# Cross-attention and gated MLP in one kernel: a new order of work in the first ten steps

**Trace summary.** How to read it: one execution, slowest core, us unless ns; L and a number is a source line. 1 busy time by engine, 2 the same in 40 slices (tenths; PEclk the granted TensorE clock), 3 DMA queues, 4 the chain that set the end, 5 groups by cost and what they waited for, 6 DMA issues and landing times.

```text
span 1227.7 us, 18526 instructions
## 1 busy us (share of the span) xinstructions
PE 1175.5 (96%) x5875; PEld 586.4 (48%) x5952; DVE 860.5 (70%) x1418; ACT 609.4 (50%) x1058; POOL 290.4 (24%) x405
## 2 busy tenths in 40 slices
PE   2778999999999999999999999999999999999998
PEld 1333545445454544545455454545545454454543
DVE  5777867777676777767777776777777677775532
ACT  1446364564545555454554645555464545545322
POOL 2245222232121222212122222212222122221100
PEclk9878999999999999999999999999999999999999
DMA  8977725445263543526344362535436253450000
GB/s 241 231 175 105 198 83 165 112 127 165 87 175 98 150 128 119 167 76 176 114 147 120 115 186 75 176 92 153 135 100 194 84 167 96 125 160 36 1 35 34
DMA packets 100161, 157.22 MB, mean 128 GB/s; under 512 B 15841, under 2 KB 27105, under 8 KB 99937
## 3 DMA queue, kind: packets, MB, share of 16 engines
q1 hardware_dynamic: 96800, 152.89, 42.5%
q0 software_dynamic: 3264, 3.15, 3.0%
HBM read 97.78 MB, written 50.33 MB: 121 GB/s over the span
## 4 chain that ended last, share of the span: by engine, by line
PE 92%; DMA 2%; DVE 2%; SPq 2%; issue 1%; ACT 1%; POOL 0%; ACTq 0%; DVEq 0%
PE bank L675 18%; PE bank L651 18%; PE bank L659 17%; PE bank L623 14%; PE bank L600 5%; PE bank L588 5%; PE bank L567 5%; PE bank L604 5%; PE bank L528 2%; DMA kraw<-in_ctx_turned 1%; PE bank L635 1%; DMA hi_scratch<-xT_hi 1%; PE bank L575 1%; SPq L206 0%; SPq L214 0%
## 5 line engine op out<-in xcount | busy, mean ns | idle before, releaser
L445 ACT ACTIVATE gate<-bank 128x512 bf16<-128x512 f32 x256 | 152.0, 594 | 236.3 <-PE bank L651 234.9
L651 PE MATMUL bank<-xqT,wg 128*128 128x512 bf16 x990 | 257.1, 381 | 1.8
L659 PE MATMUL bank<-xqT,wg 128*128 128x512 bf16 x981 | 255.9, 379 | 1.5
L803 DVE TENSOR_REDUCE negmax<-bank 128x4 f32<-128x512 f32 x256 | 174.5, 690 | 115.4 <-PE bank L567 115.1
L675 PE MATMUL bank<-wl,act_raw 128*128 128x512 fp8e4 x1024 | 250.7, 381 | 0.0
L853 DVE TENSOR_TENSOR act_raw<-bank,gate 128x512 fp8e4<-128x512 f32 x256 | 174.6, 683 | 36.3 <-PE bank L659 28.6
L411 ACT ACTIVATE probs<-bank 128x512 f32<-128x512 f32 x256 | 139.9, 591 | 117.1 <-PE bank L588 116.5
L659 PEld LDWEIGHTS bank<-xqT,wg 128*128 128x128 fp8e4 x1024 | 99.0, 98 | 122.2 <-DVE act_raw L853 4.7
L322 POOL TENSOR_TENSOR attn_lo<-attn,attn_hi 128x512 fp32r<-128x512 f32 x64 | 81.7, 1277 | 306.3 <-ACT attn_hi L425 306.3
L675 PEld LDWEIGHTS bank<-wl,act_raw 128*128 128x128 fp8e4 x1024 | 86.5, 98 | 121.1 <-issue 37.9
L567 PE MATMUL bank<-kbd,xT_hi 128*128 128x512 f32 x256 | 132.7, 522 | 9.4 <-ACT xqT L438 3.9
(11 more groups left out here) (54 smaller groups left out, 1377.4 us busy)
## 6 DMA issues: line engine op xcount, KB each, us to landing
qT<-hi_scratch SPq DMA_DIRECT2D x128, 256.0 KB, 4.0
x_t<-in_x SPq DMA_DIRECT2D x64, 256.0 KB, 2.9
hi_scratch<-xT_hi SPq DMA_DIRECT2D x64, 256.0 KB, 2.0
lo_scratch<-xT_lo SPq DMA_DIRECT2D x64, 256.0 KB, 2.4
kbd<-kT SPq DMA_DIRECT2D x256, 64.0 KB, 2.9
qT<-lo_scratch SPq DMA_DIRECT2D x64, 256.0 KB, 3.3
out<-out_t SPq DMA_DIRECT2D x64, 256.0 KB, 2.1
kraw<-in_ctx_turned SPq DMA_DIRECT2D x192, 64.0 KB, 2.5
```

The lines of the kernel that those rows point to most:

```text
L445: nc.scalar.activation(gate[t % 2][:], g_bank[t % 2][:], ACT.Gelu_apprx_tanh).then_inc(gelu_done, 1)
L651: mm = nc.tensor.matmul(g_bank[m % 2][:], wg8[:, m // 2, 0, c, m % 2 * P:(m % 2 + 1) * P], xqT[q % 2][:, c, :], start=(c == 0), stop=(c == ...
L659: mm = nc.tensor.matmul(f_bank[m % 2][:], wg8[:, m // 2, 1, c, m % 2 * P:(m % 2 + 1) * P], xqT[q % 2][:, c, :], start=(c == 0), stop=(c == ...
L803: nc.vector.tensor_reduce(negmax[s % 2][:].rearrange("p (j g) -> p g j", j=J)[:, g, :], b[:].rearrange("p (j t) -> p j t", j=J), AX.X, ALU ...
```

**Starting point.**

| | before |
|---|---|
| median of three runs | 1232.21 us (1225.27 to 1232.76) |
| the profiled execution: its time / its span | 1229.52 us / 1227.7 us |
| granted clock, mean | 0.986 |
| TensorE matmuls busy | 1175.5 us (96%) |
| TensorE weight loads busy | 586.4 us (48%) |
| VectorE busy | 860.5 us (70%) |
| ScalarE busy | 609.4 us (50%) |
| GpSimd busy | 290.4 us (24%) |
| DMA | 157.22 MB, mean 128 GB/s |
| chain that ended last, by engine | PE 92%, DMA 2%, DVE 2%, SP queue 2% |

**Reference program.**

```python
def attention(q, k, v, Wc, bc):                  # k = v = ctx_512
    qh = q.reshape(b, s, 4, 4, 32).transpose(0, 2, 3, 1, 4)
    kh = k.reshape(b, s, 4, 32).transpose(0, 2, 1, 3)
    vh = v.reshape(b, s, 4, 32).transpose(0, 2, 1, 3)
    probs = softmax(einsum('bghsd,bgtd->bghst', qh, kh) / sqrt(32))
    out = einsum('bghst,bgtd->bghsd', probs, vh)
    return out.transpose(0, 3, 1, 2, 4).reshape(b, s, 512) @ Wc.T + bc

def qdot(x, w):                                  # fp8 operands, bf16 result
    return jnp.dot(x.astype(E4M3), w.astype(E4M3), preferred_element_type=BF16)

def ffn(x, w_gating, w_linear):
    return qdot(gelu(qdot(x, w_gating[0])) * qdot(x, w_gating[1]), w_linear)

x = x + attention(layernorm(x), ctx_512, ctx_512, Wc, bc)
x = x + ffn(layernorm(x), w_gating, w_linear)
```

**Patch.**

- The queries of sequence j+1 are turned, split and stored towards the end of step j, in place of the start of step j+1 (TensorE, ScalarE, VectorE and SyncE's queue).
- The fp8 inputs of the MLP are turned by a multiplication with the identity, straight from fp8 into a float32 bank; the widening to bf16 on ScalarE and its tile are gone, in the periods too. For the first quad they go to the queries' bank (`bank[0]`) and not to `bank[1]`, and the waits that guard the banks follow.
- In step 8 the last two maxima and their transpose come ahead of the scores.
- The eight gating loads move from steps 2 to 9 to steps 6 to 9 and the start of period 0; the four linear loads of steps 8 and 9 become one load in period 0. The projection weights are loaded in step 2 and not in step 1, and split at the end of step 3 and not in the middle of it.
- The context and the linear weights are laid out on the host as their loads read them (one run of memory for each partition).
- GpSimd's, ScalarE's and VectorE's other work in a step is put in another order.

```diff
...
@@ -106,7 +105,7 @@
             return bank[0] if s < 2 * R else q_bank
 
         def xq_bank_of(s):
-            return (bank[1] if s < R else k_bank)[:].bitcast(BF16)
+            return bank[0] if s < R else k_bank
 
         def maxT_bank(s):
             return bank[5] if s < 2 * R else emax_bank[1] if s % R != 2 else emax_bank[0]
...
@@ -233,24 +232,27 @@
             load_x(3)
             sp.wait_ge(c_pool, 5)
             load_ctx(0)
+            queries_hi(0)
+            queries_lo(0)
             for j in range(STEPS):
                 if j < R:
                     load_x(R + j)
                 if filled(j):
-                    queries_hi(j)
-                    queries_lo(j)
                     keys_spread(j)
                     queries_hi_back(j)
                     queries_lo_back(j)
                 if j < FILL:
                     load_keys(j + 2)
-                if j == 1:
+                if j == 2:
                     sp.dma_start(wc_f32, wc_t_in.rearrange("p (j n) -> p j n", j=J)).then_inc(wc_in, 16)
                     sp.dma_start(bc_rows[:], bc.rearrange("(a n) -> a n", a=1).broadcast_to([P, D])).then_inc(bc_in, 16)
                 if j == 2:
                     load_ctx(1)
                 if filled(j - 1):
                     maxima(j - 1)
+                if filled(j + 1):
+                    queries_hi(j + 1)
+                    queries_lo(j + 1)
                 if R <= j < 2 * R:
                     load_x(R + j)
                 if j == 2 * R:
@@ -332,36 +334,36 @@
             def load_gating(k):
                 pool.dma_start(wg8[:, k].rearrange("p a c n -> p (a c n)"), w_gating[k]).then_inc(wg_in[k], 16)
 
-            def load_linear(c):
-                pool.dma_start(wl8[:, 4 * c:4 * c + 4, :],
-                               w_linear[512 * c:512 * c + 512, :].rearrange("(m p) d -> p m d", p=P)).then_inc(wl_in, 16)
+            def load_linear():
+                pool.dma_start(wl8[:], w_linear).then_inc(wl_in, 16)
 
             for i in range(2):
                 nc.gpsimd.memset(kbd[i][:].rearrange("p j g t -> p (j g t)").bitcast(F32), 0.0).then_inc(c_pool, 1)
             rstd_first(0)
             rstd_first(1)
             for j in range(STEPS):
+                if j >= 6:
+                    load_gating(j - 6)
                 if filled(j - 2):
-                    load_gating(j - 2)
+                    bias(j - 2)
+                if filled(j + 2):
+                    rstd_first(j + 2)
+                if j >= FILL:
+                    rstd_first(j)
+                if filled(j - 3):
+                    attn_low(j - 3)
                 if first_quad(j - 4):
                     rstd_second(j - 4)
-                if filled(j + 2):
-                    rstd_first(j + 2)
-                if filled(j - 3) and j - 3 < 6:
-                    attn_low(j - 3)
-                if filled(j - 2):
-                    bias(j - 2)
-                if j == FILL + 1:
-                    attn_low(6)
-                if j >= FILL:
-                    rstd_first(j)
-                    load_linear(2 * (j - FILL))
-                    load_linear(2 * (j - FILL) + 1)
             for n in PERIODS:
                 a, b = (n + 2) * R, (n + 1) * R
+                if n == 0:
+                    for k in range(STEPS - 6, WB):
+                        load_gating(k)
                 for m in range(MC):
                     if quad(n + 1) and m == 1:
                         attn_low(b + 3)
+                    if n == 0 and m == 2:
+                        load_linear()
                     if quad(n + 2) and m in (3, 6):
                         rstd_first(a + 2 + m // 6)
                     if quad(n + 1) and m in (3, 6, 9, 12):
...
@@ -424,19 +426,13 @@
                     act.wait_ge(proj_done, s - R + 1)
                 nc.scalar.activation(attn_hi[s % R][:], attn[:], ACT.Copy).then_inc(ahi_done, 1)
 
-            def widen(s):
-                act.wait_ge(xq8_done, s + 1)
-                if s >= 2:
-                    act.wait_ge(xt_done, s - 1)
-                nc.scalar.activation(xqb[s % 2][:], xq8[s % 2][:], ACT.Copy).then_inc(xqb_done, 1)
-
             def turned(s):
                 q, k = s // R, s % R
                 act.wait_ge(xt_done, s + 1)
                 if q >= 2:
                     act.wait_ge(upf_done, MC * (q - 1))
                 nc.scalar.activation(xqT[q % 2][:, :, k * S:(k + 1) * S],
-                                     xq_bank_of(s)[:, 0:D].rearrange("p (c t) -> p c t", c=KC), ACT.Copy).then_inc(xqT_done, 1)
+                                     xq_bank_of(s)[:].rearrange("p (c t) -> p c t", c=KC), ACT.Copy).then_inc(xqT_done, 1)
 
             def gelu(t):
                 act.wait_ge(upg_done, t + 1)
@@ -451,29 +447,28 @@
                 nc.scalar.activation(y16[s % 2][:], d_bank[s % 2][:], ACT.Copy).then_inc(y_done, 1)
 
             keys_hi(0)
+            queries_hi(0)
             for j in range(STEPS):
-                if filled(j):
-                    queries_hi(j)
-                if filled(j + 1):
-                    keys_hi(j + 1)
-                if first_quad(j - 6):
-                    turned(j - 6)
                 if filled(j - 3):
                     reciprocal(j - 3)
+                if first_quad(j - 5):
+                    turned(j - 5)
                 if filled(j - 2):
                     exp(j - 2, 0)
                     exp(j - 2, 1)
-                if j == 3:
-                    for c in range(J):
-                        weights_hi(c)
                 if filled(j - 3) and j - 3 < 6:
                     attn_high(j - 3)
                 if filled(j - 2):
                     exp(j - 2, 2)
-                if first_quad(j - 5):
-                    widen(j - 5)
+                if filled(j + 1):
+                    queries_hi(j + 1)
                 if filled(j - 2):
                     exp(j - 2, 3)
+                if filled(j + 1):
+                    keys_hi(j + 1)
+                if j == 3:
+                    for c in range(J):
+                        weights_hi(c)
             attn_high(FILL - 2)
             reciprocal(FILL - 1)
             for n in PERIODS:
@@ -489,8 +484,6 @@
                         keys_hi(a + m // 3)
                     if quad(n):
                         gelu(n * MC + m)
-                    if quad(n + 1) and m in (5, 8, 11, 14):
-                        widen(b + m // 3 - 1)
                     if quad(n + 1) and m in (7, 10, 13):
                         turned(b + m // 3 - 2)
                 if quad(n + 2) and n >= 0:
@@ -522,6 +515,8 @@
                 pe.wait_ge(xn_done, s + 1)
                 if s >= 1:
                     pe.wait_ge(qlo_done, s)
+                if filled(s) and s >= 6:
+                    pe.wait_ge(xqT_done, s - 5)
                 if s % R == 0 and s >= FILL:
                     pe.wait_ge(nT_done, s)
                 for g in range(G):
@@ -541,8 +536,6 @@
                         pe.wait_ge(nT_done, s)
                     elif g == 1 and s >= 1:
                         pe.wait_ge(max_done, G * s)
-                        if s >= 5:
-                            pe.wait_ge(xqT_done, s - 4)
                 elif i < 2:
                     b = max_bank
                     if i == 0 and g == 0 and s >= R:
@@ -626,13 +619,16 @@
                     mm.then_inc(proj_done, 1)
 
             def inputs_turned(s):
-                pe.wait_ge(xqb_done, s + 1)
+                pe.wait_ge(xq8_done, s + 1)
+                if first_quad(s):
+                    pe.wait_ge(qlo_done, min(s + 6, FILL))
                 if s % R == 0 and s >= R:
                     pe.wait_ge(attn_done, s + R)
                 if s >= 1:
                     pe.wait_ge(xqT_done, s)
                 for c in range(KC):
-                    mm = nc.tensor.transpose(xq_bank_of(s)[:, c * S:(c + 1) * S], xqb[s % 2][:, c * P:(c + 1) * P], ident_b[:])
+                    mm = nc.tensor.matmul(xq_bank_of(s)[:, c * S:(c + 1) * S], xq8[s % 2][:, c * P:(c + 1) * P], ident_b[:],
+                                          start=True, stop=True)
                 mm.then_inc(xt_done, 1)
 
             def up(q, m):
...
@@ -691,25 +686,30 @@
                     values(j - 3)
                 if first_quad(j - 4):
                     projection(j - 4, 0)
+                if first_quad(j - 5):
+                    inputs_turned(j - 5)
                 if filled(j - 1):
                     scores_for_max(j - 1, 2)
+                if j == FILL:
+                    scores_for_max(j - 1, 3)
+                    maxima_turned(j - 1)
                 if filled(j - 2):
                     scores(j - 2, 0)
                     scores(j - 2, 1)
                 if first_quad(j - 4):
                     projection(j - 4, 1)
-                if filled(j - 1):
+                if filled(j - 1) and j < FILL:
                     scores_for_max(j - 1, 3)
```

(58 more changed lines are left out.)

**Predicted.** TensorE, almost without waits from the first up-projection, was taken to bound the periods, so gains had to come from the fill: 4 + 7 + 3 + 4 - 4 = 14 us, giving 1218 us, range 1207 to 1229.

**Outcome.** Change in run time: +0.28%.

The changed kernel took 1233.26 us (median of 20 runs, 1231.97 to 1235.95), the kernel before 1230.28 us (20 runs, 1225.27 to 1233.62). The ratio is 1.0028, with a 95% interval of 1.0018 to 1.0038: slower by 0.3%, about 3.4 us. The profiled execution took 1231.97 us and its span is 1230.2 us, against 1227.7 us before.

The account below looks back on a forecast made before the run.

Parts of the forecast that it names:

- most of the weights' 28.7% of the DMA engines' time moves behind the congested stretch: In the fill, GpSimd's weight loads fill 28.7% of 16 DMA engines over 130 us; most would move later, within 4 us gained.
- That TensorE has no wait of note from the first up-projection on, so that whatever comes must come from the fill: From about 113 us TensorE is 1041.42 of 1047.00 us busy, so dropping ScalarE's widening gains nothing in the periods.
- The sum for the fill, 14 us: In the fill, gains of 4, 7, 3 and 4 us less 4 us for VectorE's limit make 14 us.
- The first scores' wait for the negated maxima, 4 us: In the fill, the first scores wait 7.8 us for a store behind full DMA queues; deferring weights was to gain 4 us.
- The turned inputs, 7 us: In steps 5 to 8, their bank and the widening hold TensorE 3.9 and 3.1 us; both go, gaining 7 us.
- the returned clock: In the fill, shorter stalls may restore TensorE's granted clock, 0.61 between 70 and 80 us: perhaps 4 us gained.
- The maxima's transposes, 3 us: In the fill they wait 10.5 us, up to 3.7 where VectorE splits projection weights; splitting later was to gain 3 us.
- the limit for which I had taken 4 us off: In the fill, VectorE is 9.49 of 10 us busy between 60 and 70 us, so steps cannot shrink much: minus 4 us.
- The way I named to slower: New in-order places in ScalarE's and TensorE's queues add 3 us to five steps: 1247 us; slower by over 1%, chance 0.06.

**Why the prediction was wrong.**

I had forecast 1218 us, faster by 14 us, with a range of 1207 to 1229; the kernel became 3.4 us slower.

**The main cause.** The weight loads that the change defers out of the fill land on the up stage of period 0 (from its first up- to its first down-projection), whose own transfers then come late. With only the weights put back where they had been, the changed kernel took 1225.75 us, 0.43% faster than before; with only the deferral made, the kernel before took 1235.55 us, 0.46% slower. In the changed kernel the up stage took 55.90 us against 46.37 us, and with the weights back 46.59 us. In it TensorE waited 6.41 us for the spread keys, 0.96 us for a gelu that stood in ScalarE's list behind a copy of keys that had not landed, and then worked at a granted clock of 0.50 from 137.6 to 142.4 us.

**The step that failed** was that most of the weights' 28.7% of the DMA engines' time moves behind the congested stretch, which I booked, with the wait for the negated maxima, as a gain of 4 us and at no cost. I priced what the loads leave and not what they join. The price stood in the trace before: 28.7% of 130 us is 37 us of all 16 engines for 3.15 MB, and 113 to 130 us was itself a stretch with a DMA share of 1.01. Now 20.9 us of that (61.4% of 34 us) fell into the first 34 us of period 0, in place of 14.1 us (41.6%), and the last load ended 11 us after the first spread keys were issued and not just ahead of them. The Trainium skill, page "DMA: Bandwidth & Descriptors", section "Issuing engines are not separate DMA queues", says that transfers issued by different engines run on the same 16 DMA engines and interleave. The trace agrees: with GpSimd's queue at 61.4%, SyncE's raw keys took 10.9 us to land and not 2.6.

**That TensorE has no wait of note from the first up-projection on, so that whatever comes must come from the fill,** was half right. The work there did not change: from the first down-projection to the end it was 1067.90 us against 1067.96, and turning straight from fp8 cost TensorE nothing. But a stage without waits before is not one that cannot get them.

**The sum for the fill, 14 us,** was too high as well: the fill ended 6.97 us earlier. The deferral alone, in the kernel before, ended it 4.04 us earlier. The rest of the change, with the weights put back, ended it 2.63 us earlier: at the fourth transpose of the maxima (TensorE turns the negated row maxima once for each of the eight sequences of the fill) it was 4.27 us behind (61.05 against 56.78 us), it gained 7.60 us from there to the seventh, and lost 0.70 us up to the end of the fill. So period 0 took 9.53 us that I had not counted, and the fill kept back 7 us that I had.

**The first scores' wait for the negated maxima, 4 us,** fell from 7.8 to 2.2 us, and the second transpose of the maxima came at 29.74 us in place of 34.42, a gain of 4.7 us. The deferral that I had named was at most half of it: the wait was 6.2 us with the deferral alone, 4.9 us in the changed kernel with the weights put back, and 5.3 us in the changed kernel with the projection weights and the bias rows loaded a step earlier again. By the fourth transpose (56.53 against 56.78) the gain was gone. Part of that was a new wait that I had not counted: the bias rows are now loaded a step later while GpSimd's use of them stands ahead of the next normalisation in its list, and GpSimd stood 16.5 us. With the projection weights and the bias rows loaded a step earlier again it stood 9.4 us and the fill ended 2.5 us earlier.

**The turned inputs, 7 us,** came out at the right size by luck. From the fourth to the seventh transpose of the maxima the changed kernel needed 31.14 us against 38.78 (7.6 us less). With the weights put back it needed 31.18 us, with the deferral alone 36.97 us, so this gain belongs to the new order and not to the deferral. But the waits that I had added up are not what went: in this stretch those of the turned inputs fell from 5.0 to 2.2 us, those for the maxima rose from 3.9 to 5.8, and 5.33 of the 7.64 us are TensorE's busy time, 24.74 us in place of 30.07, at a granted clock of 0.95 in place of 0.78. That is the returned clock, which I had counted apart with 4 us; no run shows which of the moves brought it back.

**The maxima's transposes, 3 us**: over the whole fill their waits fell from 10.5 to 8.8 us, 1.7 us. VectorE was busy 9.4 to 9.8 of 10 us between 60 and 80 us, the limit for which I had taken 4 us off.

**The way I named to slower**, the new places in the in-order lists adding 3 us to each of five steps, did not happen: from the fourth transpose of the maxima to the eighth the steps took 39.31 us in place of 48.88. ScalarE's in-order list did matter, but in period 0 and for want of data.

**What to carry to other kernels.**

A load that is deferred is not gone: give it a price in the stage that receives it, from its share of the DMA engines' time and from what has to land there within a few microseconds. A stage with TensorE at 99% busy can still depend on transfers of 3 us that may not take 11. A gain at the start of a pipeline is only worth what is left of it at the next landmark, so compare the two kernels at the same instruction of each stage, and not at the end alone.

**What had not been expected of the hardware.**

The weights cost the DMA engines far more per counted byte than other traffic. Over the whole changed kernel GpSimd's queue used 2.7% of 1230.2 us for 3.15 MB (95 GB/s of 16 engines' time), SyncE's 42.9% for 152.89 MB (290 GB/s). Between 106 and 140 us of the changed kernel GpSimd's queue used 20.9 us of 16 engines for 2.10 MB (100 GB/s) and SyncE's 9.2 us (27.1% of 34 us) for 2.60 MB (282 GB/s). The loads turn float32 into fp8, and the counted bytes are those of the fp8 tiles. That is borne out by the page of the profile:

```profile
HBM read 97.78 MB, written 50.33 MB: 120 GB/s over the span
```

Four bytes for each counted weight byte (12.6 MB) together with the inputs, contexts, projection weights, bias rows and the queries read back (85.2 MB, from their shapes) give that sum. Fewer and longer packets did not help: GpSimd's queue used 41.1% of 34 us for 1.31 MB in 720 packets with the weights back, and 41.0% for 1.31 MB in 288 packets with only the gating loads back. No run loads the same weights without the conversion, so whether the price is that of the conversion or of GpSimd's queue is open.
